# The fourth state addition of a Mamba scan: from a GpSimd tensor operation to an adding DMA

## The chip, the core and the metric

One core of a Trainium2 chip runs the whole program. The metric is device microseconds for one execution. Times in the text are microseconds (us) unless marked ns. PE is TensorE, PEld its weight loads, DVE VectorE, ACT ScalarE, POOL GpSimd, SP SyncE.

## The reference, cut to what matters

The program is a decoder layer: a Mamba mixer, a quantised product with a context matrix, and a quantised gated feed-forward, each added to the residual. The change is in the mixer's state recurrence, on 2 sequences of 512 tokens, with 2048 channels and 16 states:

```python
def step(state, xs):
    d_t, B_t, C_t, u_t = xs
    dA = jnp.exp(d_t[..., None] * A)
    state = dA * state + (d_t * u_t)[..., None] * B_t[:, None, :]
    y_t = jnp.einsum('bdn,bn->bd', state, C_t)
    return (state, y_t)
...
y = jnp.swapaxes(ys, 0, 1) + u * D_param
y = y * jax.nn.silu(gate)
return y @ W_out.T
```

So y of a channel and a token is a sum over 16 states n of state times C.

## The kernel before

The mixer runs in 8 groups G (`NG`; 2 sequences by 4 groups of 512 channels). A group has 16 steps, one for each state n, numbered s = 16 G + n over the program. All are unrolled, and the order on each engine is the order in which the code is written. One step takes:

- POOL, `times_b` (L770): 4 products of 128x512, delta times u times B, into `hbuf[s % 4]`. They are issued one step ahead: in its iteration s, POOL makes the products of step s + 1.
- ACT, `decay` (L661): 4 exponentials into two PSUM banks.
- DVE, `scan` (L931): 4 scans over 512 tokens, one for each 128 channels, in place in `hbuf`.
- PE, `turn_state` (L499): for each of 4 tiles t of 128 tokens, four 128x128 transposes into a PSUM bank `turn[t % 2]`, so that tokens lie on partitions and C is a scalar of the partition.
- The addition over the states, `acc += turn * C`: DVE does it for tiles 0 to 2 in one instruction (`add_states`, L942 for n = 0, L945 after that). For tile 3 (`ZT`) it is split wherever n is at least 1: ACT writes turn times C to `part[k % 2]` (`scaled_state`, L671), and POOL adds `part` to `acc` (`add_part`, L789). k counts these additions, 15 in a group and 120 in all. This one is the fourth accumulation.

POOL's iteration s is: the 4 products of step s + 1, then `add_part(s - 2)`, then in the first steps of a group one product of the finished group with its gate (`gated`, L796, steps 2 to 5), and later in a group one product delta times u of the next group (`times_u`, L778). ACT may write `part[k % 2]` when addition k - 2 is done. POOL starts addition k when ACT has written part k and addition k - 1 is done. When a group's additions are all done, PE turns `acc` back (`turn_y`, L508, one 128-channel block in each of the steps 0 to 3 of the next group), DVE adds u times D (`sum_y`, L923), POOL multiplies by the gate, and SP stores the result (L282). PE reaches the first `turn_y` behind the `turn_state` of step 0, and behind it in PE's queue stands the `turn_state` of step 1. At the very end of the mixer the last group's `turn_y` stands behind 16 chunks of the output projection (`wout_last`, L538).

SP's queue holds, in program order, the loads of B rows (L266), of projection weights (L248, which wait for PE to free a ring of two), of gate weights (L272), and the stores of y. At a group's start ACT applies the silu of the gate, with an activation table load before it and one behind it (`silu_gate`, L682 and L683).

Of the kernel before, what the change touches and what calls it, by code (L numbers as in the profile page):

```python
# [9 lines left out]
ALU = mybir.AluOpType  # L10
# [8 lines left out]
D, N, R, TAPS = 2048, 16, 64, 4  # L19
# [22 lines left out]
def mixer(nc, keep, x, wu, wg, chan, wxT, wdtT, lnw, woutT, u_dram, bt_dram, yT_dram, attn_dram):  # L42
# [10 lines left out]
    with ctx:  # L53
        def sb(name, shape, dt=F32):
            return ctx.enter_context(nc.sbuf_tensor(name, shape, dt))

        def sem(name):
            return ctx.enter_context(nc.semaphore(name))
# [15 lines left out]
        acc = sb("acc", [P, 2, TT, GD * P])  # L74
        part = sb("part", [P, 2, GD * P])
# [99 lines left out]
        part_added = sem("part_added")  # L175
# [15 lines left out]
        def u_steps(G):  # L191
            return 1 if G == GROUPS - 1 else 2
# [20 lines left out]
        def bank_turn(G, m, tt):  # L213
            return N * TT * G + TT * m + tt + 1

        ZT = TT - 1
# [4 lines left out]
        def mac(s, tt):  # L221
            G, n = s // N, s % N
            return (TT * N - N + 1) * G + (TT + ZT * (n - 1) if n else 0) + tt + 1

        def moved_count(s):
            return (N - 1) * (s // N) + s % N
# [157 lines left out]
        def _(pe):  # L384
# [33 lines left out]
            def take_m(user):  # L418
                if m_at[user] >= 1:
                    kind, G, *j = m_users[m_at[user] - 1]  # L420
                    if kind == "ssm":
                        pe.wait_ge(ssm_added, G + 1)
                    elif kind == "dt":
                        pe.wait_ge(delta_done, GD * G + j[0] + 1)
                    else:
                        pe.wait_ge(y_sum, GD * G + j[0] + 1)
# [75 lines left out]
            def turn_y(G, j):  # L502
                take_m(("y", G, j))
                if j == 0:
                    pe.wait_ge(mac_done, mac(N * G + N - 1, ZT - 1))
                    pe.wait_ge(part_added, (N - 1) * (G + 1))
                for t in range(TT):
                    last = pe.transpose(bank_m[:, t * P:t * P + P], acc[:, G % 2, t, j * P:j * P + P], ident[:, :])  # L508
                last.then_inc(y_turned, 1)
# [54 lines left out]
            for G in range(NG):  # L564
                b, g = G // GROUPS, G % GROUPS
                for n in range(N):
                    for t in range(TT):
                        turn_state(G, n, t)
                        if b == 0 and n < GD * u_steps(G):
                            per = KC // u_steps(G)  # L570
                            k = per * (n % u_steps(G))
# [16 lines left out]
            for j in range(GD):  # L588
                turn_y(NG - 1, j)
# [4 lines left out]
        def _(act):  # L594
# [69 lines left out]
            def scaled_state(s):  # L664
                G, n = s // N, s % N
                k = moved_count(s)
                act.wait_ge(turned, bank_turn(G, n, ZT))
                if k >= 3:
                    act.wait_ge(part_added, k - 2)
                c = R + N + n  # L670
                act.activation(part[:, k % 2, :], turn[ZT % 2][:, :], ACT.Copy,  # L671
                               scale=pn[:, G // GROUPS, ZT, c:c + 1]).then_inc(part_done, 1)
# [41 lines left out]
            for G in range(NG):  # L714
                b, g = G // GROUPS, G % GROUPS
                for n in range(N):
                    s = N * G + n
# [15 lines left out]
                    if s >= 1 and moved(s - 1, ZT):  # L733
                        scaled_state(s - 1)
# [14 lines left out]
                    for j in gate_copies(G, n):  # L749
                        gate_copy(G, j)  # L750
            scaled_state(STEPS - 1)
            for j in gate_copies(NG - 1, N):
                gate_copy(NG - 1, j)
# [5 lines left out]
        def _(pool):  # L759
# [21 lines left out]
            def add_part(s):  # L781
                k = moved_count(s)
                pool.wait_ge(part_done, k)
                if s % N == 1:
                    pool.wait_ge(mac_done, mac(s - 1, ZT))
                else:
                    pool.wait_ge(part_added, k - 1)
                a = acc[:, s // N % 2, ZT, :]
                pool.tensor_tensor(a, a, part[:, k % 2, :], ALU.add).then_inc(part_added, 1)  # L789

            def gated(G, j):
                i = GD * G + j
# [25 lines left out]
            for G in range(NG):  # L818
                b, g = G // GROUPS, G % GROUPS
                for n in range(N):  # L820
                    s = N * G + n
                    if s + 1 < STEPS:
                        for j in range(GD):
                            times_b(s + 1, j)
                    if s >= 2 and moved(s - 2, ZT):
                        add_part(s - 2)
                    if G == GROUPS - 1 and n == RMS_AT:
                        rms(1)
                    if G >= 1 and 2 <= n < 2 + GD:
                        gated(G - 1, n - 2)  # L830
                    for j in delta_chunks(G, n - 3):
                        times_u(G + 1, j)
            for s in (STEPS - 2, STEPS - 1):
                add_part(s)
# [1165 lines left out]
```

## Time and profile before

| | |
|---|---|
| median of 3 runs | 1770.86 us (1770.48 to 1774.33) |
| the profiled execution's own time | 1774.07 us |
| its span in the trace | 1772.3 us |
| DVE busy | 1386.7 us, 78% of the span |
| POOL busy | 969.1 us, 55% |
| the mixer's steps | from 186 to 1178 us of the span |

The profile lists for each group of instructions its busy time, the mean of one, and the idle time of its engine just before them with what ended it. A row of the timeline is a start, a duration, the engine, the line, the operation with output and input, how many instructions were merged in it, and in brackets the idle time before it and who ended that.

### The profile page before, as it was taken

The numbers are of one execution on the slowest core, as the hardware profiler recorded it, in microseconds if no ns is written. First come the engines' busy times: TensorE is split into PE (matmuls) and PEld (weight loads), VectorE is DVE, ScalarE is ACT, GpSimd is POOL, SyncE is SP. The second block draws the span as 40 slices with busy tenths as digits, with TensorE's granted clock in tenths as the row PEclk, the third lists the DMA queues.
The fourth block names the chain that finished last, engine by engine and source line by source line (L and its number), as shares of the span: only waits on it lengthen the run. The fifth ranks groups of instructions, "written<-read, shape, count | busy, mean of one in ns | idle before, by whom it ended". The sixth has DMA issues, their size and how long they took to land. (4 is left out here: it accounts for less than half of the span.)

```text
span 1772.3 us, 18711 instructions
## 1 busy us (share of the span) xinstructions
PE 1453.4 (82%) x5879; PEld 774.0 (44%) x5912; DVE 1386.7 (78%) x1748; ACT 847.9 (48%) x1213; POOL 969.1 (55%) x793
## 2 busy tenths in 40 slices
PE   5999578778789877688888887888999379999788
PEld 3444334444444444444444444443444255555333
DVE  4423899989989999999999898953674658888684
ACT  1212556565566446566465565532322467878200
POOL 0000979879779778898988898930000012222530
PEclk8999788989989989679999899998999689999889
DMA  4343221431321321324616516626520234352004
GB/s 152 95 150 128 85 72 54 129 107 36 129 102 58 107 73 41 102 66 160 220 48 213 176 64 212 238 101 231 201 69 27 74 137 178 127 183 92 24 0 166
DMA packets 73676, 205.15 MB, mean 116 GB/s; under 512 B 6800, under 2 KB 24336, under 8 KB 68784
## 3 DMA queue, kind: packets, MB, share of 16 engines
q1 hardware_dynamic: 70416, 188.29, 31.4%
q10 hardware_dynamic: 3168, 15.73, 2.4%
q8 instruction: 46, 0.75, 0.2%
q14 instruction: 46, 0.38, 0.1%
HBM read 176.66 MB, written 27.33 MB: 115 GB/s over the span
## 5 line engine op out<-in xcount | busy, mean ns | idle before, releaser
L931 DVE TENSOR_TENSOR_SCAN hbuf<-decay,hbuf 128x512 f32<-128x512 f32 x512 | 610.7, 1208 | 37.7 <-ACT decay L661 37.7
L661 ACT ACTIVATE decay<-delta,chan_sb 128x512 f32<-128x512 f32 x512 | 350.2, 688 | 414.6 <-DVE hbuf L931 413.7
L499 PE MATMUL turn<-ident,hbuf 128*128 128x128 f32 x2048 | 349.2, 302 | 200.7 <-DVE hbuf L931 164.8
L499 PEld LDWEIGHTS turn<-ident,hbuf 128*128 128x128 f32 x2048 | 262.4, 154 | 478.8 <-DVE hbuf L931 243.0
L945 DVE SCALAR_TENSOR_TENSOR acc<-turn,pn,acc 128x512 f32<-128x512 f32 x360 | 261.9, 728 | 27.5 <-PE turn L499 26.1
L789 POOL TENSOR_TENSOR acc<-acc,part 128x512 f32<-128x512 f32 x120 | 153.1, 1276 | 57.8 <-ACT part L671 57.5
L1793 POOL TENSOR_TENSOR hid<-gs,us 128x512 f32 (+1 forms) x44 | 56.2, 1284 | 194.6 <-ACT gs L1753 181.8
L770 POOL TENSOR_TENSOR hbuf<-wout,sx 128x512 f32<-128x512 f32 x128 | 158.7, 1274 | 0.4 <-POOL wout L778 0.2
L770 POOL TENSOR_TENSOR hbuf<-du,b_more 128x512 f32<-128x512 f32 x128 | 158.9, 1276 | 0.0
L770 POOL TENSOR_TENSOR hbuf<-wout,b_more 128x512 f32<-128x512 f32 x128 | 158.6, 1273 | 0.0
L770 POOL TENSOR_TENSOR hbuf<-du,sx 128x512 f32<-128x512 f32 x128 | 158.5, 1273 | 0.0
L1675 PE MATMUL bank<-codes,wT 128*128 128x512 bf16 (+1 forms) x683 | 153.8, 382 | 1.3 <-ACT wout L1736 0.2
L481 PE MATMUL bank_g<-wout,codes 128*128 128x512 f32 x256 | 136.9, 622 | 0.0
L413 PE MATMUL bank_u<-wout 128*128 128x512 f32 x224 | 118.8, 652 | 0.9 <-DVE wout L858 0.9
L1325 POOL TENSOR_TENSOR rstd<-rstd,mhalf 128x1 f32<-128x1 f32 x16 | 12.9, 807 | 175.4 <-DVE rstd L1364 175.4
L1675 PEld LDWEIGHTS bank<-codes,wT 128*128 128x128 bf16 (+1 forms) x704 | 69.8, 99 | 79.7 <-issue 3.2
L413 PE MATMUL bank_s<-wout 128*128 128x512 f32 x208 | 100.3, 598 | 0.0
L481 PE MATMUL bank_s<-wout,codes 128*128 128x512 f32 x192 | 100.1, 603 | 0.0
L812 POOL TENSOR_TENSOR rs<-rs,mhalf 128x12 f32<-128x12 f32 x2 | 4.5, 2272 | 147.4 <-DVE rs L898 147.4
L671 ACT ACTIVATE part<-turn,pn 128x512 f32<-128x512 f32 x120 | 80.2, 668 | 6.3 <-PE turn L499 6.3
L796 POOL TENSOR_TENSOR y_out<-y_out,gbuf 128x512 f32<-128x512 f32 x32 | 40.6, 1269 | 70.9 <-DVE y_out L923 64.0
L1184 PE MATMUL bank_o<-wout,codes 128*128 128x512 f32 x128 | 58.0, 614 | 3.9 <-PEq L53 3.9
(208 smaller groups left out, 2173.2 us busy)
## 6 DMA issues: line engine op xcount, KB each, us to landing
wout<-in_woutT SPq DMA_DIRECT2D x48, 512.0 KB, 4.2
codes<-in_wg SPq DMA_DIRECT2D x8, 2048.0 KB, 7.7
sx<-bt_scratch SPq DMA_DIRECT2D x64, 256.0 KB, 3.2
b_more<-bt_scratch SPq DMA_DIRECT2D x64, 256.0 KB, 3.4
raw_d<-in_w_down SPq DMA_DIRECT2D x8, 1376.0 KB, 5.7
wout<-in_w_gate SPq DMA_DIRECT2D x21, 512.0 KB, 4.1
wout<-in_w_up SPq DMA_DIRECT2D x21, 512.0 KB, 4.8
wout<-in_wu SPq DMA_DIRECT2D x18, 512.0 KB, 3.5
```

The costliest lines, as they stand in the source:

```text
L413: last = pe.matmul(u_bank(i)[:, :], w_ring[:, i % 2, k * P:k * P + P], xT[:, k, b * L:b * L + L], start=(k == 0), stop=(k == KC - 1))
L481: mm = pe.matmul(gate_bank(G, j)[:, :], wg_buf[:, k, j * P:j * P + P], xT[:, k, b * L:b * L + L], start=(k == 0), stop=(k == KC - 1))
L499: last = pe.transpose(turn[t % 2][:, j * P:j * P + P], hbuf[:, s % 4, j, t * P:t * P + P], ident[:, :])
L661: act.activation(decay_bank[q % 2][:, :], delta[:, G % 2, j, :], ACT.Exp, scale=a_col(GD * (G % GROUPS) + j, n)).then_inc(dA_done, 1)
L671: act.activation(part[:, k % 2, :], turn[ZT % 2][:, :], ACT.Copy, scale=pn[:, G // GROUPS, ZT, c:c + 1]).then_inc(part_done, 1)
L770: pool.tensor_tensor(hbuf[:, s % 4, j, :], du[G % 2][:, j, :], b_row[s % 4], ALU.mult).then_inc(dbu_done, 1)
L789: pool.tensor_tensor(a, a, part[:, k % 2, :], ALU.add).then_inc(part_added, 1)
L931: dve.tensor_tensor_scan(h, decay_bank[q % 2][:, :], h, 0.0, ALU.mult, ALU.add).then_inc(scan_done, 1)
L945: dve.scalar_tensor_tensor(a, state, pn[:, G // GROUPS, t, c:c + 1], a, ALU.mult, ALU.add)\
L1184: last = pe.matmul(bank_o[w % 2][half][:, :], (keep.yT if w < 2 else yT)[:, w % 2, c, :], wout[:, c, half * 512:half * 512 + 512], start=( ...
L1675: last = pe.matmul(banks[b][0:r, :], wT[:, c % 2, m, k, 0:r], keep.codes[:, k, b * L:b * L + L], start=(k == 0), stop=(k == KC - 1))
L1793: pool.tensor_tensor(hid[0:r, bass.ds(c, 1), b * L:b * L + L], gs[0:r, b:b + 1, :], us[0:r, b:b + 1, :], ALU.mult)\
```

## The change

POOL no longer runs the tensor operation of `add_part`. It issues a DMA with an add: the DMA engines read `part` and add it to `acc`, both in SBUF. The DMA counts its semaphore up by 16 when it is complete, so the three waits that count additions are scaled by 16. Nothing else changes; 120 instructions are replaced.

```diff
             def turn_y(G, j):
...
                     pe.wait_ge(mac_done, mac(N * G + N - 1, ZT - 1))
-                    pe.wait_ge(part_added, (N - 1) * (G + 1))
+                    pe.wait_ge(part_added, 16 * (N - 1) * (G + 1))
...
             def scaled_state(s):
...
                 if k >= 3:
-                    act.wait_ge(part_added, k - 2)
+                    act.wait_ge(part_added, 16 * (k - 2))
...
             def add_part(s):
...
                 if s % N == 1:
                     pool.wait_ge(mac_done, mac(s - 1, ZT))
                 else:
-                    pool.wait_ge(part_added, k - 1)
-                a = acc[:, s // N % 2, ZT, :]
-                pool.tensor_tensor(a, a, part[:, k % 2, :], ALU.add).then_inc(part_added, 1)
+                    pool.wait_ge(part_added, 16 * (k - 1))
+                pool.dma_start(acc[:, s // N % 2, ZT, :], part[:, k % 2, :], accum_op=ALU.add).then_inc(part_added, 16)
```

On POOL, in the middle of group 0, two steps stand before the change as follows (`wout` and `du` hold delta times u, `sx` and `b_more` the rows of B):

```order
L770 TENSOR_TENSOR hbuf<-wout,sx 128x512 [waits turned,b_in1]
L770 TENSOR_TENSOR hbuf<-wout,sx 128x512 x3
L789 TENSOR_TENSOR acc<-acc,part 128x512 [waits part_added,part_done]
L778 TENSOR_TENSOR du<-delta,ubuf 128x512 [waits u_in,delta_done]
L770 TENSOR_TENSOR hbuf<-wout,b_more 128x512 [waits turned,b_in2]
```

With the change the same place reads:

```order
L770 TENSOR_TENSOR hbuf<-wout,sx 128x512 [waits turned,b_in1]
L770 TENSOR_TENSOR hbuf<-wout,sx 128x512 x3
L788 DMA acc<-part 128x512 [waits part_added,part_done]
L778 TENSOR_TENSOR du<-delta,ubuf 128x512 [waits u_in,delta_done]
L770 TENSOR_TENSOR hbuf<-wout,b_more 128x512 [waits turned,b_in2]
```

The addition keeps its place and its waits; only its kind is another, and the lines below it move up by one.

## Rows read from the trace of the kernel before

**Rows 1.** The page: costliest groups of instructions, busy, mean, idle before and its releaser.

```profile
L931 DVE TENSOR_TENSOR_SCAN hbuf<-decay,hbuf 128x512 f32<-128x512 f32 x512 | 610.7, 1208 | 37.7 <-ACT decay L661 37.7
...
L789 POOL TENSOR_TENSOR acc<-acc,part 128x512 f32<-128x512 f32 x120 | 153.1, 1276 | 57.8 <-ACT part L671 57.5
```

**Rows 2.** Groups 4, 5: us of PE, PEld, DVE, ACT, POOL; clock, DMA share, GB/s.

```profile
709.50:824.20 114.70, 86.72 (x344) 52.07 (x344) 109.63 (x122) 66.96 (x102) 107.40 (x88) 0.76 0.27 90
824.20:943.60 119.40, 98.33 (x409) 53.52 (x410) 109.76 (x122) 68.60 (x105) 107.39 (x88) 0.97 0.47 155
```

**Rows 3.** Timeline of POOL at the start of group 4 (products of step 64).

```profile
695.52 4.96 POOL L770 TENSOR_TENSOR hbuf<-wout,sx 128x512 f32<-128x512 f32 x4
700.43 1.28 POOL L789 TENSOR_TENSOR acc<-acc,part 128x512 f32<-128x512 f32 x1
...
712.71 1.28 POOL L789 TENSOR_TENSOR acc<-acc,part 128x512 f32<-128x512 f32 x1
```

**Rows 4.** Timeline of DVE there: scans of step 64, then of step 65.

```profile
701.93 2.32 DVE L931 TENSOR_TENSOR_SCAN hbuf<-decay,hbuf 128x512 f32<-128x512 f32 x2
...
716.17 1.22 DVE L931 TENSOR_TENSOR_SCAN hbuf<-decay,hbuf 128x512 f32<-128x512 f32 x1 [3.04 <-ACT decay L661]
```

**Rows 5.** Timeline of PE there.

```profile
714.14 0.88 PE L508 MATMUL bank_m<-ident,acc 128*128 128x128 f32 x4
...
719.22 1.97 PE L499 MATMUL turn<-ident,hbuf 128*128 128x128 f32 x8 [4.20 <-DVE hbuf L931]
```

**Rows 6.** Timeline of POOL, PE and DVE at the start of group 5.

```profile
827.04 1.27 POOL L789 TENSOR_TENSOR acc<-acc,part 128x512 f32<-128x512 f32 x1
...
834.14 1.97 PE L499 MATMUL turn<-ident,hbuf 128*128 128x128 f32 x8 [2.86 <-DVE hbuf L931]
...
839.00 1.26 POOL L796 TENSOR_TENSOR y_out<-y_out,gbuf 128x512 f32<-128x512 f32 x1 [5.78 <-DVE y_out L923]
840.22 4.95 POOL L770 TENSOR_TENSOR hbuf<-du,sx 128x512 f32<-128x512 f32 x4
...
847.71 2.32 DVE L931 TENSOR_TENSOR_SCAN hbuf<-decay,hbuf 128x512 f32<-128x512 f32 x2
```

**Rows 7.** Timeline of ACT, POOL and DVE near the end of group 7.

```profile
1147.94 4.96 POOL L770 TENSOR_TENSOR hbuf<-du,b_more 128x512 f32<-128x512 f32 x4
...
1152.40 0.67 ACT L671 ACTIVATE part<-turn,pn 128x512 f32<-128x512 f32 x1
...
1153.14 1.27 POOL L789 TENSOR_TENSOR acc<-acc,part 128x512 f32<-128x512 f32 x1 [0.24 <-ACT part L671]
...
1156.95 2.33 DVE L931 TENSOR_TENSOR_SCAN hbuf<-decay,hbuf 128x512 f32<-128x512 f32 x2
...
1165.26 0.67 ACT L671 ACTIVATE part<-turn,pn 128x512 f32<-128x512 f32 x1
```

**Rows 8.** The end of the mixer: the last addition and PE's first turn of acc.

```profile
1176.44 1.26 POOL L789 TENSOR_TENSOR acc<-acc,part 128x512 f32<-128x512 f32 x1 [5.14 <-ACT part L671]
...
1191.04 0.60 PE L508 MATMUL bank_m<-ident,acc 128*128 128x128 f32 x4
```

**Rows 9.** DMA issues of the page: KB each, median us from issue to landing.

```profile
codes<-in_wg SPq DMA_DIRECT2D x8, 2048.0 KB, 7.7
sx<-bt_scratch SPq DMA_DIRECT2D x64, 256.0 KB, 3.2
...
yT_scratch<-y_out SPq DMA_DIRECT2D x32, 256.0 KB, 2.3
```

**Rows 10.** Timeline of SP's queue in group 5.

```profile
845.62 2.92 SPq L248 DMA_DIRECT2D wout<-in_woutT  x2
848.58 0.43 SPq L282 DMA_DIRECT2D yT_scratch<-y_out  x1
```

**Rows 11.** Waits for DMAs on PE and DVE, 820 to 1178: total, times, longest.

```profile
PEld bank_u L524 <- DMA wout<-in_woutT: 5.0, 4, 2.7
...
DVE y_out L923 <- DMA yT_scratch<-y_out: 3.1, 3, 1.2
```

## The prediction

> **What bounds the kernel now.** The change touches only the mixer's steps, so I read first the costliest groups of instructions for who waits for whom there. DVE's 512 scans carry 610.7 us, and all of DVE's idle time before them, 37.7 us, was ended by ACT's exponentials, none by POOL, although each scan also needs a product that POOL makes [rows 1]. The 120 additions took POOL 153.1 us, 1276 ns each, and POOL itself stood idle 57.8 us before them for ACT's `part` [rows 1]. The busy times by stretch say the same: in group 4 DVE works 109.63 of 114.70 us and POOL 107.40; in group 5 109.76 and 107.39 of 119.40 [rows 2]. So DVE sets the pace and POOL is a close second. The question is how far ahead POOL runs, which no sum of busy time tells.
>
> The timelines tell it. At its shortest in the loaded groups, the four products of step 64 run on POOL from 695.52 for 4.96 us, so the first is there at 695.52 + 1.24 = 696.76, and its scan is the second of the pair that DVE begins at 701.93, at about 703.1 [rows 3, 4]. POOL leads by 6.3 us. At each group's start it is held back for DVE's `sum_y` (5.78 us at 839.00); the products that follow it, of step 84, have their first ready at 840.22 + 1.24 = 841.46, and its scan is the second of the pair from 847.71, at 848.87: 7.4 us of lead [rows 6]. So from the hold to the next group's start the lead only goes from 7.4 to 6.3 us: POOL and DVE run at nearly the same pace. Late in group 7, step 126's first product is ready at 1149.2 and scanned at 1158.1, a lead of 8.9 [rows 7].
>
> **The change, part by part.** (1) POOL loses 120 tensor operations of 1.276 us [rows 1] and gains 120 DMA issues of c us each. The trace has no DMA issued by POOL, so c has to be bounded. The nearest rows are those of SP's queue: 0.43 us for a store of 256 KB, and 2.92 / 2 = 1.46 us for each of two back-to-back loads [rows 10]. I take c = 1.2, near the upper one, because a bound from another engine's queue says least about the lower end; POOL's work is then unchanged within 0.1 us a step. What would c do to the path? For a shorter c nothing: DVE never waited for POOL, so up to 1.276 - 0.43 = 0.85 us an addition goes into POOL's idle time. For a longer c the lead shrinks by c - 1.276 with each of the 15 additions of a group, and the hold of 5.78 us at the next start takes the lateness up again: at the upper end 15 x (1.46 - 1.28) = 2.7 us of a lead of 6.3. Also nothing.
>
> The Trainium skill ("DMA: Bandwidth & Descriptors", Latency and other measured facts) puts the first byte of a DMA issued by GpSimd at about 1 us and that of one from SP or ACT at about 0.6 us. An estimate of c from that page is thus 1.0 us, which would leave POOL 0.3 us an addition freer than now; the sum would be the same. No run here shows it yet.
>
> (2) The addition now takes time to land, L from the start of the issue, where it took 1.27 us. Bounds: a 256 KB store of `y_out` landed in 2.3 us and a 256 KB load of B rows in 3.2, counted from the issue; the longest median of the rows is 7.7 us, for 2 MB [rows 9]. The addition moves 256 KB but reads `acc` as well as `part`, so I take 4 us, nearest to the 256 KB rows with the second read on top. Three things wait for the landing:
>
> - POOL's next addition, whose turn comes c + 4.96 = 6.2 us after the start of this one at the earliest [rows 7]. L = 4 is hidden; above 6.2 POOL would stand.
> - ACT's write of part k + 2, two steps on. Where steps are shortest, part 123 is written at 1152.40 and its addition starts at 1153.14; part 125 starts at 1165.26, 12.1 us later [rows 7]. Where POOL starts an addition 2 us later than ACT allows, 10 us remain. Hidden.
> - PE's first `turn_y` of each group. This is the tightest. At the end of group 3 the last addition starts at 712.71 and ends at 713.99, and PE begins to turn `acc` at 714.14 [rows 3, 5]: there is no slack before the turn. But behind it PE does nothing until 719.22, for 4.20 us, because DVE's scans of step 65 are late [rows 5], and those are late because ACT's silu and its table loads hold the exponentials back (3.04 us of DVE) [rows 4]. So the turn may start as late as 719.2 - 0.9 = 718.3, 5.6 us after the start of the addition. L = 4 delays PE by 2.8 us inside that gap. At the start of group 5 the addition starts at 827.04 and the next transposes, after a wait for DVE, at 834.14 [rows 6]: 834.1 - 0.9 - 827.0 = 6.2 us are allowed. The other starts have the same pattern and I count them as this one. At the end of the mixer the last addition starts at 1176.44 and its turn at 1191.04, behind the output projection [rows 8]: 14.6 us. All hidden, price 0.
>
> If that cover were gone (c and L both at their upper ends), group 4 pays first: its turn would come 2.7 + 7.7 - 5.6 = 4.8 us late.
>
> (3) The DMA engines get 120 transfers more, 31.5 MB read twice and written once. They are busy 27% of group 4 and 47% of group 5 [rows 2]. If one addition keeps them busy for 2 us, most of the 2.3 us in which a 256 KB store lands [rows 9], a step of 119.40 / 16 = 7.5 us gets 27% more; at 47% they don't fill up. What could be late then are loads that someone waits for now: PE waits 5.0 us for the projection weights and DVE 3.1 us for the store of y, in which the store itself is held in SP's queue behind two weight loads (2.92 us) [rows 10, 11]. These 7 waits are all that a slower landing would lengthen at once (4 and 3 times). Without contention they stay, +0; if each landed a whole half of the 2 us later, that is 7 x 1 = +7. I take +1, near the lower end, since two streams that interleave slow each other only while both are in flight.
>
> (4) The scaled semaphore counts cost nothing; they are the same waits. The sum against the profiled execution: 1774.07 + 0 + 0 + 1 = 1775.1. That execution was 3.2 us above the median of 1770.86, so for a median I predict **1772 us**. About 0.2% (3.5 us) is what a measurement of this kernel can tell from no change.
>
> **The rivals.**
>
> *The issue is long (slower).* If POOL is held for c = 2.3 us, it becomes the bound. The lead of 6.3 us is used up by 15 additions once c exceeds 1.276 + 6.3 / 15 = 1.70 us; this is where it decides. At 2.3 each of groups 4, 5 and 6 pays 15 x 1.02 - 6.3 = 9.0 us, and group 7, with a lead of 8.9 at its end, 6.4 [rows 7]; groups 0 to 3 hold most of POOL's 57.8 us of waits for `part` [rows 1], which take the lateness up. PE's turns, then late too, fall into the same stalls. 3 x 9.0 + 6.4 = +33 is what it may cost, and as steps that got longer give POOL some of it back, I take +30, **1801 us**. For it: no row bounds POOL's issue, and POOL's busy share of 94% in group 4 [rows 2] leaves little. Against it: the nearest rows all lie under 1.5 us. Chance 20%.
>
> *The landing is long (slower).* If L is nearer the 7.7 us of the large loads, POOL's next addition waits up to 1.5 us in a step, which the lead of 6.3 takes up where only some steps have it, and PE's turns come 7.7 - 5.6 = 2.1 us late at the start of group 4 and 1.5 at groups 5 to 7: 2.1 + 3 x 1.5 = 6.6. About +6, **1777 us**; it decides from L = 6.2. For it: two reads and an add in flight, beside 512 KB loads. Against it: 256 KB transfers land in 2.3 to 3.2 us. Chance 12%.
>
> *DVE holds the issue up (slower).* POOL's issue might have to stand back while DVE runs. DVE is busy 95% of group 4 [rows 2]; a wait for the rest of one scan, up to 1.2 us, on top of c = 1.2 gives 2.4, by the sum above 3 x (15 x 1.12 - 6.3) + 7.9 = 39, less the same part, about +35, **1806 us**. Against it: POOL's additions take 1.276 us on average and 1.27 one by one, beside scans throughout [rows 1, 7], so POOL's access to SBUF isn't held by them now. Chance 4%. The Trainium skill ("SBUF — State Buffer", Who interferes with whom) says that descriptors which GpSimd writes are locked out while VectorE is in one of its two-port modes, and lists copies, casts and `tensor_scalar` for these; the scans here are none of these, and no run here shows such a lock.
>
> *POOL's time comes back (faster).* If c is 0.43, POOL is 0.85 us a step earlier, the gate products and their stores may come sooner, and the 3.1 us that DVE waits for stores go [rows 11]: 1771 - 3, **1768 us**; it decides from a gain of 3.5, so only with something more. Against it: the store at 848.58 was held by SP's weight loads, since POOL had finished that product at 840.3 [rows 6, 10]. Chance 8%.
>
> **How the numbers follow.** The forecast (within 0.2%) holds 54%, the three slower rivals 36%, the faster one 8%, and 2% I leave to a gain that I don't see. So faster 0.10, same 0.54, slower 0.36. The range: below, 1767, just under the 1768 of the faster rival; above, the long issue reaches 1801, and I cut at 1800, which leaves half of the long-issue cases and some faster ones out, under 2 in 10. The likeliest case's own range is 1768 to 1775.
>
> **What the changed profile would show.** Right: POOL's busy time in the mixer falls or stays, DVE's idle time still never ends on POOL, the additions land 3 to 5 us after their issue, PE's first turn of each group comes 1 to 3 us later and the next transposes don't, and DVE's busy and idle time from 186 to 1178 stay. Wrong: scans released by POOL's products (c above 1.70), POOL standing before additions for the previous one's landing (L above 6.2), the turn of group 3's `acc` past 718, or PE's waits for projection weights above the 5.0 us of now.

## The result and the profile after

The changed kernel takes 1793.24 us (median of 4 runs, 1783.97 to 1795.16) against 1772.59 us (4 runs, 1770.48 to 1775.28) of the kernel before beside it: a ratio of 1.0105 with a 95% interval of 1.0066 to 1.0144. That is slower by about 20 us, outside the likeliest case and inside the range. The profiled execution took 1794.01 us.

Its page, first part 1 (busy us of each engine), then the new queue (packets, MB, share of the 16 DMA engines), then the costliest groups (busy us, mean ns of one | idle before and its releaser), then the DMA issues (KB each, median us to landing):

```profile
PE 1460.3 (81%) x5912; PEld 776.3 (43%) x5912; DVE 1391.1 (78%) x1748; ACT 848.3 (47%) x1213; POOL 924.8 (52%) x793
...
q0 software_dynamic: 17280, 31.46, 10.0%
...
L930 DVE TENSOR_TENSOR_SCAN hbuf<-decay,hbuf 128x512 f32<-128x512 f32 x512 | 612.0, 1212 | 39.4 <-ACT decay L661 39.3
...
L944 DVE SCALAR_TENSOR_TENSOR acc<-turn,pn,acc 128x512 f32<-128x512 f32 x360 | 263.2, 731 | 43.0 <-PE turn L499 41.7
L788 POOL DMA_DIRECT2D acc<-part x120 | 109.6, 913 | 107.5 <-ACT part L671 62.0
...
acc<-part POOLq DMA_DIRECT2D x120, 256.0 KB, 4.7
wout<-in_woutT SPq DMA_DIRECT2D x48, 512.0 KB, 4.8
codes<-in_wg SPq DMA_DIRECT2D x8, 2048.0 KB, 9.2
```

Compared with [rows 1] and [rows 9]: the scans are as long as before and still wait only for ACT's `decay`, so POOL, busy 924.8 us, is nowhere the bound. DVE's new idle time lies in front of its additions (L944). There it waits 41.7 us for PE's `turn`; it was 26.1 us. PE is late, and the waits of the mixer say for what (total us, times, longest):

```profile
DVE acc L944 <- PE turn L499: 41.7, 41, 4.6
DVE hbuf L930 <- ACT decay L661: 39.3, 33, 3.2
...
PE bank_m L508 <- DMA acc<-part: 28.9, 7, 7.1
...
POOL acc L788 <- DMA acc<-part: 27.1, 10, 5.4
...
PE bank_u L524 <- DMA wout<-in_woutT: 8.8, 7, 3.4
...
DVE y_out L922 <- DMA yT_scratch<-y_out: 5.0, 4, 2.1
```

PE waits 28.9 us in seven places for an adding DMA to land. These are the first `turn_y` of groups 1 to 7: 2.67, 3.91, 0.94, 7.13, 3.73, 4.72 and 5.78 us. PE's waits for the projection weights went from 4.1 to 8.8 us, DVE's for the store of y from 3.1 to 5.0. POOL's own 27.1 us for landings release no scan, but some of them make a group's last addition late, as the second stretch below shows.

The start of group 4 in the timeline (start, length, idle before and its releaser), which answers to [rows 3 to 5]:

```profile
713.07 0.33 SPq L272 DMA_DIRECT2D codes<-in_wg  x1
...
716.42 1.23 POOL L788 DMA_DIRECT2D acc<-part  x1
...
720.96 1.22 DVE L930 TENSOR_TENSOR_SCAN hbuf<-decay,hbuf 128x512 f32<-128x512 f32 x1 [3.04 <-ACT decay L661]
...
725.77 1.09 PE L508 MATMUL bank_m<-ident,acc 128*128 128x128 f32 x4 [7.13 <-DMA acc<-part]
...
726.65 1.70 PE L499 MATMUL turn<-ident,hbuf 128*128 128x128 f32 x7
727.75 0.75 DVE L944 SCALAR_TENSOR_TENSOR acc<-turn,pn,acc 128x512 f32<-128x512 f32 x1 [2.02 <-PE turn L499]
```

The addition is issued 3.35 us behind SP's load of 2 MB of gate weights (`codes<-in_wg`), and both are then in flight. It lands 9.2 us later. PE's queue is in order, so the transposes of the state behind `turn_y` (L499), whose scan began at 720.96 and took 1.22 us, begin at 726.65, and DVE stands 2.02 us for them. The landing of this addition, as the profile gives it for line L788 there:

```profile
DMA to landing us min/median/max: 9.2/9.2/9.2
```

The median of all 120 is 4.7 us (3.3 to 10.9). The last additions of groups 0 to 6, on which the seven waits above stand, took 3.3, 7.6, 7.9, 9.2, 6.8, 6.6 and 7.7 us; from group 1 on each of them flies beside the 2 MB load.

But the landing of the last addition is not all that PE waits for. POOL may not issue it before the addition ahead of it has landed. At the start of group 6 (POOL after, then the landing of the addition issued at 953.15, then POOL before):

```profile
953.15 0.88 POOL L788 DMA_DIRECT2D acc<-part  x1 [0.62 <-DMA acc<-part]
...
960.83 0.88 POOL L788 DMA_DIRECT2D acc<-part  x1 [1.84 <-PE turn L499]
```
```profile
DMA to landing us min/median/max: 7.1/7.1/7.1
```
```profile
940.01 1.29 POOL L789 TENSOR_TENSOR acc<-acc,part 128x512 f32<-128x512 f32 x1
...
946.14 1.29 POOL L789 TENSOR_TENSOR acc<-acc,part 128x512 f32<-128x512 f32 x1
```

Issues that were 6.13 us apart are now 7.68 apart. The first of the two lands at 960.30 and POOL issues the next 0.54 us later, with its products done at 958.99 and ACT's `part` at 957.79; the profile puts the 1.84 us down to PE, for which `add_part` does not wait here. The same holds for the first addition of each pair at the starts of groups 1, 5 and 7: it lands after 10.9, 6.5 and 7.0 us, and the last one is issued 0.54 us behind. At group 1 this is the whole reason for PE's wait of 2.67 us, since the last addition itself lands in 3.3 us; the one ahead of it, issued at 309.00, is 0.3 us behind the 2 MB load. So at groups 1, 5, 6 and 7 PE's turn stands behind two landings in a row.

The second path is in group 5, where the projection weights are loaded (after, then PE before):

```profile
884.48 3.47 SPq L248 DMA_DIRECT2D wout<-in_woutT  x2
...
893.18 2.08 PE L524 MATMUL bank_u<-wout 128*128 128x512 f32 x2 [3.40 <-DMA wout<-in_woutT]
...
897.86 0.75 DVE L944 SCALAR_TENSOR_TENSOR acc<-turn,pn,acc 128x512 f32<-128x512 f32 x1 [4.59 <-PE turn L499]
```
```profile
881.04 1.23 PE L524 MATMUL bank_u<-wout 128*128 128x512 f32 x2 [1.25 <-DMA wout<-in_woutT]
```

PE waits 3.40 us for a load that is used 8.7 us after its issue began; before, the same one was issued at 874.36 and its product ran at 881.04, 6.7 us behind. DVE stands 4.59 us for the transposes behind it. With the wait comes a lower clock: PE's granted clock falls to half (the 1.2 GHz level) while PE stands and stays there from 891.24 to 898.06, 6.8 us instead of 3.4 before. Just behind the wait the same two products take 2.08 us instead of 1.23, and over the whole step the granted clock is 0.71 instead of 0.81. In step 7 of group 7, where PE now waits 1.22 us for weights, it is 0.81 instead of 1.00 and the step takes 8.97 us instead of 6.43.

The load shares the DMA engines with more than before. The stretches of groups 4 and 5 (busy us of PE, PEld, DVE, ACT, POOL; clock, DMA share, GB/s), from scan to scan; [rows 2] are groups 4 and 5 of before, cut some 6 us later:

```profile
707.70:825.60 117.90, 86.05 (x342) 51.20 (x340) 110.12 (x123) 66.89 (x101) 102.05 (x89) 0.75 0.44 106
825.60:949.80 124.20, 100.92 (x408) 54.11 (x408) 109.86 (x123) 68.31 (x104) 101.54 (x89) 0.95 0.62 180
```

DVE's work is the same as before, the stretches are longer (groups 4 and 5 took 114.70 and 119.10 us cut in the same way), and the DMA share of groups 4 to 7 is 0.44, 0.62, 0.61 and 0.73, up by 15 to 21 points from 0.23, 0.47, 0.45 and 0.56.

**Where the time went, by steps.** A step is the time from its first scan to the next step's. From the first step's first scan to the last step's it takes 22.8 us longer than before. Of that, 7.7 us are in step 2 of groups 1 to 7, the step whose scans follow the late `turn_y`; 10.0 us in steps 4 to 8 of groups 5 to 7, in which the previous group's output is projected with the loaded weights; 2.5 us in step 9 of group 3; and 2.6 us elsewhere. In this table each kernel's profiled execution is compared with that of the kernel before.

| kernel | step 2, groups 1-7 | steps 4-8, groups 5-7 | step 9, group 3 | to the last step |
|---|---|---|---|---|
| changed kernel | +7.7 | +10.0 | +2.5 | +22.8 |
| last addition a tensor operation | +0.5 | +6.4 | +2.5 | +9.1 |
| 32 of 512 columns | -0.2 | -1.3 | +2.5 | +0.9 |
| kernel before, more traffic | 0.0 | +4.5 | 0.0 | +4.2 |
| turn one step later | -4.8 | +11.1 | +2.5 | +11.8 |
| gate load later | +0.3 | +25.7 | +2.5 | +28.5 |
| gate load later, kernel before | -0.2 | +18.2 | 0.0 | +20.6 |
| products wait, kernel before | 0.0 | -1.9 | -1.9 | -6.4 |
| products wait | +5.6 | +5.5 | -2.8 | +8.8 |

A profile is one execution, and the changed kernel's runs spread over 11 us. The last row shows what that means: that kernel differs from the changed one in a single step of group 3, and still its second column reads 5.5 instead of 10.0. So differences of up to 4 or 5 us between cells say little, and the cells don't add up to a ratio; the ratios of the many runs stand with each experiment.

### The profile page after: what moved, and what is told of

It reads as the page before. It is cut to its first block and busy times, and to the rows that moved or that the text cites. A ratio compares the mean times of both kernels' runs of the same rounds, so it can differ in the third digit from the quotient of the medians.

```text
span 1792.2 us, 18744 instructions
## 1 busy us (share of the span) xinstructions
PE 1460.3 (81%) x5912; PEld 776.3 (43%) x5912; DVE 1391.1 (78%) x1748; ACT 848.3 (47%) x1213; POOL 924.8 (52%) x793
## 3 DMA queue, kind: packets, MB, share of 16 engines
q0 software_dynamic: 17280, 31.46, 10.0%
## 5 line engine op out<-in xcount | busy, mean ns | idle before, releaser
L499 PE MATMUL turn<-ident,hbuf 128*128 128x128 f32 x2048 | 347.8, 301 | 178.9 <-DVE hbuf L930 144.4
L499 PEld LDWEIGHTS turn<-ident,hbuf 128*128 128x128 f32 x2048 | 264.6, 154 | 457.1 <-DVE hbuf L930 220.0
L944 DVE SCALAR_TENSOR_TENSOR acc<-turn,pn,acc 128x512 f32<-128x512 f32 x360 | 263.2, 731 | 43.0 <-PE turn L499 41.7
L788 POOL DMA_DIRECT2D acc<-part x120 | 109.6, 913 | 107.5 <-ACT part L671 62.0
L770 POOL TENSOR_TENSOR hbuf<-wout,b_more 128x512 f32<-128x512 f32 x128 | 164.5, 1461 | 0.0
L770 POOL TENSOR_TENSOR hbuf<-du,b_more 128x512 f32<-128x512 f32 x128 | 163.8, 1440 | 0.0
L770 POOL TENSOR_TENSOR hbuf<-du,sx 128x512 f32<-128x512 f32 x128 | 163.1, 1420 | 0.0
L770 POOL TENSOR_TENSOR hbuf<-wout,sx 128x512 f32<-128x512 f32 x128 | 162.6, 1399 | 0.4 <-POOL wout L778 0.2
L1674 PE MATMUL bank<-codes,wT 128*128 128x512 bf16 (+1 forms) x704 | 159.0, 385 | 0.0
L413 PE MATMUL bank_u<-wout 128*128 128x512 f32 x224 | 117.2, 644 | 0.9 <-DVE wout L857 0.9
L413 PE MATMUL bank_s<-wout 128*128 128x512 f32 x208 | 105.3, 623 | 0.0
L1324 POOL TENSOR_TENSOR rstd<-rstd,mhalf 128x1 f32<-128x1 f32 x16 | 12.9, 806 | 174.3 <-DVE rstd L1363 174.3
L524 PE MATMUL bank_u<-wout 128*128 128x512 f32 x96 | 57.5, 684 | 8.9 <-DMA wout<-in_woutT 8.8
```

Source lines behind the costliest of these rows:

```text
L413: last = pe.matmul(u_bank(i)[:, :], w_ring[:, i % 2, k * P:k * P + P], xT[:, k, b * L:b * L + L], start=(k == 0), stop=(k == KC - 1))
L499: last = pe.transpose(turn[t % 2][:, j * P:j * P + P], hbuf[:, s % 4, j, t * P:t * P + P], ident[:, :])
L524: last = pe.matmul(bank[:, :], yT_view[c], w_ring[:, q % 2, half * 512:half * 512 + 512], start=(c == 0), stop=(c == DC - 1))
L770: pool.tensor_tensor(hbuf[:, s % 4, j, :], du[G % 2][:, j, :], b_row[s % 4], ALU.mult).then_inc(dbu_done, 1)
L788: pool.dma_start(acc[:, s // N % 2, ZT, :], part[:, k % 2, :], accum_op=ALU.add).then_inc(part_added, 16)
L944: dve.scalar_tensor_tensor(a, state, pn[:, G // GROUPS, t, c:c + 1], a, ALU.mult, ALU.add)\
```

## The experiments

Theory 1: the time is lost where PE's queue stands before a group's first turn, because the last addition's landing is slow beside the gate-weight load. The main rivals: the additions' traffic, which delays loads that others wait for, and the issue on POOL.

**1. The last addition of each group stays a tensor operation.** The other 112 are adding DMAs; an existing semaphore counts the tensor ones, and the waits are adapted to it. Against the kernel before:

```
...
                 a = acc[:, s // N % 2, ZT, :]
-                pool.tensor_tensor(a, a, part[:, k % 2, :], ALU.add).then_inc(part_added, 1)
+                if s % N == N - 1:
+                    pool.tensor_tensor(a, a, part[:, k % 2, :], ALU.add).then_inc(rstd_done, 1)
+                else:
+                    pool.dma_start(a, part[:, k % 2, :], accum_op=ALU.add).then_inc(part_added, 16)
```

> The changed kernel, but the 15th and last addition of each group (n = 15) is the tensor operation again; the other 14 stay adding DMAs. Theory 1 (the cost is PE's wait for the landing of a group's last addition, 28.9 us in 7 waits, before the first turn of acc): these waits go, and with them the long steps n = 2 of groups 4 to 7; the kernel takes back 8 to 12 of the 20 us, ratio to before 1.004 to 1.006. Theory 2 (the cost is the DMA traffic, which delays loads that PE waits for): only 8 of 120 DMAs are gone, ratio stays 1.010 to 1.011.

Measured: 1782.14 us against 1773.22, ratio 1.0047 (1.0029 to 1.0065). Of the seven waits of PE at `turn_y` two are left, 0.51 and 3.59 us, the second because the tensor operation itself stands for the addition ahead of it. At the start of group 4 there is none:

```profile
712.99 1.78 POOL L793 TENSOR_TENSOR acc<-acc,part 128x512 f32<-128x512 f32 x1
...
715.40 1.06 PE L509 MATMUL bank_m<-ident,acc 128*128 128x128 f32 x4
...
720.53 1.97 PE L499 MATMUL turn<-ident,hbuf 128*128 128x128 f32 x8 [4.07 <-DVE hbuf L937]
```

The idle time before L499 is for DVE again, as in [rows 5]. Eight DMAs of 120 carry about half of the loss. What remains are PE's waits for weights, as long as in the changed kernel:

```profile
PE bank_u L525 <- DMA wout<-in_woutT: 9.8, 7, 3.5
```

**2. The DMA adds 32 of 512 columns.** The kernel leaves out 480 columns of each of these additions; issue, semaphores and their places are those of the changed kernel.

```
-    pool.dma_start(acc[:, s // N % 2, ZT, :], part[:, k % 2, :], accum_op=ALU.add)
+    pool.dma_start(acc[:, s // N % 2, ZT, 0:32], part[:, k % 2, 0:32], accum_op=ALU.add)
```

> The changed kernel with each DMA adding 32 of the 512 columns (the other 480 columns of the fourth tile's part are left out of the sum), so the issue, its place and all waits stay, and the bytes fall by 16. Theory 1: the landing falls from 4.7 us to some 2.5 to 3, which is inside the limit of 5.6 to 6.2 us after the issue; ratio 1.000 to 1.003. Theory 2: the traffic is gone, ratio 1.000 to 1.003, and PE's waits for projection weights fall from 8.8 to about 4 us. If the cost were GpSimd's issue of the DMA itself, it would stay at 1.010.

Measured: 1774.54 us, ratio 1.0006 (0.9991 to 1.0021). The queue, the issue's row, PE's waits:

```profile
q0 software_dynamic: 17280, 1.97, 2.1%
...
L788 POOL DMA_DIRECT2D acc<-part x120 | 111.3, 927 | 88.9 <-ACT part L671 68.3
```
```profile
PE bank_u L524 <- DMA wout<-in_woutT: 4.2, 3, 2.1
PE bank_m L508 <- DMA acc<-part: 4.2, 3, 2.7
```

With the issue unchanged (927 ns against 913) the loss is gone. So neither POOL's issue nor the DMA's place in the program costs anything that the runs can tell (the interval ends at 1.0021); the bytes do, by landing and by traffic, which this experiment takes away together. The median landing is 3.5 us (2.1 to 9.5) and the groups' last ones take 5.2 to 7 us from group 1 on, about what theory 1 allows.

**3. The kernel before with the traffic alone.** From step 1 of each group on, SP issues two plain stores of 184 KB from SBUF in each step, which nobody waits for on a compute engine.

```
...
+    if n >= 1:
+        i = (N - 1) * G + n - 1
+        sp.wait_ge(x_in[0], 16 + 32 * i)
+        sp.dma_start(dump_dram[0], chan_sb[:, :]).then_inc(x_in[0], 16)
+        sp.dma_start(dump_dram[1], chan_sb[:, :]).then_inc(x_in[0], 16)
...
```

> The kernel before, with the tensor operation, and in each step n = 1 to 15 two plain DMAs of 184 KB from SBUF to a scratch in HBM, issued by SP, for which no engine but SP (one step later) waits. It moves 368 KB a step, the adding DMA 256 KB read twice and written once. Theory 1: ratio within 0.2% of 1. Theory 2: ratio 1.004 to 1.010, with PE's waits for projection weights at 8 us or more and longer steps at the same places as in the changed kernel (step 9 of group 3, step 8 of group 5, step 7 of group 7).

Measured: 1776.76 us, ratio 1.0014 (1.0001 to 1.0028).

```profile
PE bank_u L530 <- DMA wout<-in_woutT: 6.1, 5, 2.8
```
```profile
wout<-in_woutT SPq DMA_DIRECT2D x48, 512.0 KB, 4.7
codes<-in_wg SPq DMA_DIRECT2D x8, 2048.0 KB, 9.1
```

The landings of the loads are those of the changed kernel (4.8 and 9.2 us), and the waits for weights rose from 4.1 to 6.1. Traffic alone costs 0.14%, hardly clear of noise, and the range expected of theory 2 is missed. The profile has +4.5 us in the steps where weights are loaded, but not at the places that were named: step 9 of group 3 is unchanged and step 8 of group 5 grew by 0.4 us, where the changed kernel has 3.0. These stores take SP's time and not POOL's queue, and 7.3% of the DMA engines' time instead of 10.0%, so their price stands only roughly for that of the adding DMAs.

**4. The turn one step later.** `turn_y` and the sum, gate and store behind it come one step later, with POOL's first addition of a group waiting for the turn of that buffer.

```
...
-    if G >= 1 and n < GD:
-        turn_y(G - 1, n)
+    if G >= 1 and 1 <= n < 1 + GD:
+        turn_y(G - 1, n - 1)
...
```

> The changed kernel, all 120 adding DMAs, with the turns of the finished group's acc, their sums, gates and stores one step later each (turns in steps 1 to 4 instead of 0 to 3). The landing then has a whole step more, about 7 us. Theory 1: PE no longer waits for landings, ratio 1.003 to 1.006, like the run with the last addition as a tensor operation. Theory 2: 1.010 or more. What the shift costs by itself is open and has to be seen with the kernel before.

Measured: 1780.36 us, ratio 1.0036 (1.0022 to 1.0051). No `turn_y` waits for a landing any more (at group 4 it runs at 724.42, 12.9 us after the addition's issue at 711.55), and step 2 is even shorter than before. PE's waits for weights stay (8.7 us). What the shift costs or gives by itself was not measured: step 2 gained 4.8 us by it, and the stores of y come later. The kernel without waits at the turn is again near 1.004, with that reservation.

**5 and 6. The gate-weight load two steps later**, in the changed kernel and in the kernel before.

```
-    if n == 1 and G >= 1:
+    if n == 3 and G >= 1:
```

> The changed kernel with one move: SP issues the 2 MB load of gate weights in step 3 of a group instead of step 1, so that the group's last adding DMA, issued in step 1, no longer flies beside it. Theory 1 as sharpened by the trace (an addition lands in 3.3 to 5 us, but in 7 to 9 us beside that load, which SP issues about 3 us ahead of it, and only this makes PE stand): landing of the last additions 4.5 to 5.5 us, PE's wait for them from 28.9 us to under 10, ratio 1.002 to 1.005. If the long landing at a group's start has another cause (the number of DMAs in GpSimd's queue, say), the landing stays at 7 to 9 us and the ratio at 1.010.

> The kernel before with the same move of the gate-weight load. No engine waits for that load or beside it there: ratio within 0.2% of 1, so that e6's gain is not the move's own. If the move itself helps, 0.997 or less, and e6 has to be read against it.

Measured: 1800.55 us against 1771.70, ratio 1.0169 (1.0142 to 1.0196); the control 1789.66 us, ratio 1.0107 (1.0082 to 1.0133). That the move itself is neutral was wrong: in the control DVE waits 20.1 us for the stores of y and PE 14.7 us for projection weights, since the 2 MB now fly beside these. The range expected of theory 1 was missed with it. But against its own control the adding DMA costs 1.0169 / 1.0107 = 1.0061 instead of 1.0105. The landings in front of the turn, counted from the first group's, are 4.1, 3.9, 4.0, 5.2, 6.4, 5.5 and 6.0 us, and the start of group 4 and the waits show what is left:

```profile
719.47 1.09 PE L508 MATMUL bank_m<-ident,acc 128*128 128x128 f32 x4 [3.19 <-DMA acc<-part]
720.67 0.43 SPq L272 DMA_DIRECT2D codes<-in_wg  x1
```
```profile
PE bank_u L524 <- DMA wout<-in_woutT: 21.3, 7, 5.5
...
PE bank_m L508 <- DMA acc<-part: 12.6, 4, 3.5
```

Step 2 of each group but the last is back at its old length (7.11 us in group 4 instead of 9.23). So at groups 2 to 4 what makes the last landing slow is the load beside it: the same DMA at the same place takes 3.9, 4.0 and 5.2 us instead of 7.6, 7.9 and 9.2 when the load is not in flight. At groups 5 to 7, where projection weights are loaded too, it falls only from 6.8, 6.6 and 7.7 to 6.4, 5.5 and 6.0, and the addition ahead of it still lands in 6.5 to 6.9 us.

**7 to 10. Can the freed time of POOL be used?** In groups 4 to 6 the addition of tile 2 goes from DVE to the adding DMA too, as one DMA of 512 KB for both tiles. ACT scales tile 2 as well.

```
...
+        def two(s):
+            return s % N >= 1 and 4 <= s // N <= 6
...
+                if two(s):
+                    pool.dma_start(acc[:, s // N % 2, ZT - 1:TT, :], cbuf[:, 2 * (k % 2):2 * (k % 2) + 2, :],
+                                   accum_op=ALU.add).then_inc(part_added, 16)
...
```

The first has the later gate load of experiment 5 and this for 45 steps; the second the same in steps 8 to 15 alone (`and s % N >= 8`).

> e6, and in groups 4 to 6 the third tile is moved as well: ACT scales tiles 2 and 3 into a free 8 KB buffer and one DMA adds both (512 KB), which costs GpSimd the same 0.6 us as one. DVE does 2 instead of 3 additions in 45 steps, 45 x 0.65 = 29 us less. If DVE is what bounds these groups, the steps of 7.1 us fall to about 6.5 and the ratio to 0.988 to 0.993. If PE with its waits for weights and the landings is the bound there (DMA engines 62% busy now, some 12% more then), the gain is lost, ratio 0.999 to 1.010.

> e8 with the third tile moved only in steps 8 to 15 of groups 4 to 6, where PE has no projection chunks and the DMA engines are freer: 24 additions of DVE, 24 x 0.65 = 16 us at most. DVE bound there: ratio 0.993 to 0.997. Traffic or PE bound: as e6.

Measured: 1831.62 us, ratio 1.0352 (1.0324 to 1.0381), and 1821.84 us, 1.0293 (1.0267 to 1.0319). Both lie above either range that was expected. Steps 10 to 13 of group 5 took 7.3 to 8.4 us instead of 6.8 to 7.1: ACT scaled tile 2 late, and PE's next transposes need its bank (36.9 us of waits of PE for this scaling in the first of the two). The next two scale tile 2 right behind the fourth `decay` and leave the gate load in its place: `scaled_state(s - 1, [ZT - 1])` ahead of the old call with `[ZT]`. The second of them has it in steps 8 to 15 alone, and the products' wait of experiment 11.

> The changed kernel with the load of gate weights where it was, the third tile moved in groups 4 to 6 as in e8, and ACT scaling the third tile right after the exponentials of chunk 3, one place earlier, so that PE's next turn does not wait for both scalings (36.9 us of PE's waits in e8). If the order on ACT was what lost DVE's 29 us in e8, the steps 8 to 15 of groups 4 to 6 fall from 7.9 us to under 6.8 and the ratio is 0.995 to 1.005. If the 512 KB landing (6.1 us against a step of about 6.5) and PE's clock and weights bound them, ratio 1.010 to 1.025.

> e10 with the third tile moved only in steps 8 to 15 of groups 4 to 6, and the wait of e12. If the scaling's place was the loss, the late steps gain 24 x 0.65 = 16 us at most and the ratio is 0.997 to 1.003, the best of the kernels with adding DMAs; if not, 1.010 to 1.020.

Measured: 1823.05 us, ratio 1.0296 (1.0278 to 1.0314), and 1811.10 us, 1.0212 (1.0194 to 1.0229). These too lie above the ranges that were expected, the second only just. The quiet steps of group 5 now alternate between 6.39 and 7.40 us, where before they took 7.06 and 6.81, so a pair is hardly shorter. The starts of the groups pay most of the loss (step 2 of groups 1 to 7 takes 28.2 us more in the first of the two, of 45.2), here at group 6 with POOL's last two additions:

```profile
963.97 0.88 POOL L812 DMA_DIRECT2D acc<-wout  x1 [0.95 <-PE turn L515]
...
964.53 0.33 SPq L288 DMA_DIRECT2D codes<-in_wg  x1
...
978.36 0.88 POOL L812 DMA_DIRECT2D acc<-wout  x1 [8.51 <-DMA acc<-wout]
...
983.52 1.09 PE L524 MATMUL bank_m<-ident,acc 128*128 128x128 f32 x4 [11.57 <-DMA acc<-wout]
```
```profile
PE bank_m L524 <- DMA acc<-wout: 32.8, 3, 11.6
```

There are three such waits, 9.62, 11.57 and 11.59 us, and step 2 of groups 5 to 7 takes 15.1 to 16.3 us instead of 7.1. The last addition is not what is slow here: it lands in 5.0 us. The one ahead of it, in flight with the 2 MB load, takes 13.8, and POOL stands 8.51 us before it may issue the last. So it is theory 1 by way of the addition before the last.

**11 and 12. Products that wait for the normalisation**, in the kernel before and in the changed one. Step 9 of group 3 grew by 2.5 us in every kernel with adding DMAs that has not this wait, the narrow one too. There DVE normalises `pn` in four tensor operations with both inputs in SBUF (start, length; count at the end). The row of three holds one of 128x256, whose shape it shows, and two of 128x64:

```profile
652.19 7.07 DVE L904 TENSOR_TENSOR pn<-pn,rs 128x256 f32<-128x256 f32 x3
...
653.12 0.85 POOL L788 DMA_DIRECT2D acc<-part  x1
653.77 5.14 POOL L770 TENSOR_TENSOR hbuf<-du,b_more 128x512 f32<-128x512 f32 x4
659.29 0.56 DVE L907 TENSOR_TENSOR pn<-pn,lnw_sb 128x384 f32<-128x384 f32 x1
```

Before, the first three took 3.63 us together and the fourth 1.52, beside the end of one set of POOL's products, its addition and the next products:

```profile
650.47 3.63 DVE L905 TENSOR_TENSOR pn<-pn,rs 128x256 f32<-128x256 f32 x3
```

One by one the three took 1.21, 1.17 and 1.18 us there, and 1.26, 5.52 and 0.22 in the changed kernel, where the second starts at 653.48, during the DMA issue, and ends with the last of the four products. The theory is that the two engines get in each other's way, and that with the shorter issue POOL's products lie over more of DVE's time. The edit holds the products of that one step back:

```
+    if G == GROUPS - 1 and n == NORM_AT + 1:
+        pool.wait_ge(pn_done, BATCH)
```

> The kernel before with one wait more: in step 10 of group 3 GpSimd starts its four products only when DVE's normalisation (four tensor operations with both inputs in SBUF) is done. Theory P (such DVE operations and GpSimd's products take turns at SBUF: 3.63 + 1.52 us beside products, 0.56 us for the fourth one alone in the changed kernel): step 9 of group 3 falls from 11.54 us to 9 to 10, at no cost since GpSimd leads by over 12 us there; 1.5 to 2.5 us of 1772, ratio 0.998 to 1.000, to be read from the step. If the length has another cause, the step stays at 11.5.

> The changed kernel with the same wait. Theory P: the 14.0 us of step 9 of group 3 (2.5 above before) fall to 10 to 12, and the ratio from 1.0105 to 1.008 to 1.010. Otherwise 14.0 stays.

Measured: the kernel before with the wait 1769.68 us against 1771.81, ratio 0.9991 (0.9980 to 1.0002), no difference that can be told; the changed kernel with it 1786.72 us, 1.0091 (1.0073 to 1.0109). In the latter the same operations, with the four products held back until they are done:

```profile
651.83 1.76 DVE L906 TENSOR_TENSOR pn<-pn,rs 128x256 f32<-128x256 f32 x3
...
653.63 0.56 DVE L909 TENSOR_TENSOR pn<-pn,lnw_sb 128x384 f32<-128x384 f32 x1
...
654.28 4.94 POOL L770 TENSOR_TENSOR hbuf<-du,b_more 128x512 f32<-128x512 f32 x4 [0.67 <-DVE pn L909]
```

The step takes 8.70 us, where it took 14.01 in the changed kernel and 11.54 in the one before (9.63 there with the wait). So in the profiles this small part of the loss, 2.5 us, comes of POOL's products beside DVE's operations and not of the adding DMA itself. The runs can't tell it: against its own control the changed kernel with the wait costs 1.0091 / 0.9991 = 1.0100, with an interval that holds the 1.0105 without it.

## Where the prediction was right and where it failed

The time of 1793.24 us lies inside the range of 1767 to 1800, and that is luck. The forecast was 1772, the likeliest case ended at 1775, and the range reached 1800 only for the sake of the long issue, which experiment 2 refutes. Three of the four signs named for being wrong came: POOL stood before additions for the landing of the one before, the turn of group 3's `acc` came at 725.77, and PEld waits 11.0 us for projection weights instead of 5.0 (PE's own row reads 8.8 instead of 4.1).

- **What bounds the kernel: right.** DVE sets the pace and POOL leads it; no scan was released by a product.
- **Step (1), the issue: right in its effect, off in its size.** I took c = 1.2 us. From an issue's start to POOL's next instruction it is 0.6 us (653.12 to 653.77 above; 759.01 to 759.62 elsewhere), though the issue's own row is longer (0.82 to 1.48, mean 0.913). It lies inside my bounds of 0.43 to 1.46. The first product behind it starts under it and the four take 5.14 us instead of 4.96, so POOL gains some 0.4 to 0.5 us an addition; its busy time in group 4 is 102.05 us instead of 107.40. As forecast for a short c, this bought nothing. The Trainium skill ("DMA: Bandwidth & Descriptors", Latency and other measured facts), whose first-byte figure I turned into an estimate of 1.0 us, gives a latency; what the row shows of POOL's time is less.
- **Step (2), the landing: this is the step that failed.** L = 4 us was near the median of 4.7. But I used one value for all places and priced it at 0 at PE's first turn, where the landings are 6.6 to 9.2 us in the loaded groups. At group 4 the landing is 3.6 us past the deadline of 5.6, and step 2 grew by 2.1 us, after a gap of 7.13 us of which 4.20 had been idle before too. What I missed stands in my own rows: the 2 MB load of [rows 9] is issued at each group's start, and it flies beside the one addition that PE waits for.
- **Also in step (2), POOL's next addition.** I called it hidden up to a landing of 6.2 us, and even in the rival gave it to POOL's lead. The lead covers the products and not the additions themselves: each waits for the landing of the one before, and the last one hands its delay on to PE. Before, the last addition was issued 2.4 us behind the first scan of step 1 at groups 5 to 7, and 6.2 us more were allowed, 8.6 in all. Now it is issued 3.0, 4.2 and 4.1 us behind that scan and has landed 9.8, 10.8 and 11.8 behind it; step 2 grew by 0.0, 2.1 and 2.9 us. ACT's `part` was hidden as said. (The 2.8 us by which L = 4 was to delay PE are 4 - 1.28 = 2.7, which changes nothing.)
- **Step (3), the traffic: right in kind, too small.** I took +1 of 0 to +7. PE's waits for weights rose by 4.7 us, and the steps around them by 10.0. Experiment 3 puts the traffic alone at 0.14% in its runs and 4.2 us in its profile; experiment 1 keeps 6.4 us in those steps with the turns on time. Some of the difference between 4.7 and 10.0 is PE's lower clock behind the waits (in the two steps above PE is busy for 7.53 us instead of 6.68 and for 6.94 instead of 5.25) and DVE's longer waits for the store of y. Whether the late turns add to it is open: the kernel of experiment 12 has them too, and reads 5.5.
- **Step (4), the semaphores: right**, nothing in experiment 2.
- **The rivals.** "The landing is long" named the mechanism and the point of decision (6.2 us), and gave it 12% and 6 us. It took 7.7 us for the upper end; the measured ones reach 9.3 for a group's last addition and 10.9 among all. Step 2 costs 7.7 us in the profile, near that 6, but by other parts: nothing at group 5, and 0.9 us at group 1, which it did not count. What made it 20 are the steps of the weights, where my term was +1, and the 2.5 us of normalisation, which no case of mine had. The long issue and DVE's hold are refuted by experiment 2, and POOL's freed time came back nowhere: in none of the ten kernels with adding DMAs was it a gain.

The sum by runs: 1.05% in all. Making the last addition a tensor operation, or the turn a step later, removes 0.58% or 0.69% (1.0047 and 1.0036); taking the load away, by the two kernels with a later load, 0.44%. Of the rest, about 0.4%, traffic made by plain stores accounts for 0.14%, and the normalisation for 2.5 us in the profile, which would be 0.14% and which the runs can't tell from nothing. The interval of 1.0105 is +-0.39%, so these shares are rough. That what remains is traffic too is not shown, and what the later turn of experiment 4 does by itself stays open.

## What to carry to other kernels

A transfer put in place of an instruction has to be priced at the one place where an in-order queue stands for it, with what else is in flight there, not with the median of its kind. Where each transfer waits for the one before, the landing of that one belongs to the price too; the lead of the issuing engine doesn't cover it. A freed engine that already runs ahead buys nothing, while the bytes are paid by whoever waits for the next load. Moving the big load out of the way only helps if nobody waits for a smaller transfer at its new place: here it cost 1% by itself.

## What the runs showed of the hardware

- **An adding DMA of 256 KB from SBUF to SBUF** lands in 3.3 us at best, 4.7 in the median, 6.6 to 9.2 at groups 2 to 7 beside a 2 MB load issued 2.7 to 5.4 us before, 10.9 where it was issued 0.3 us behind that load, and takes 17,280 / 120 = 144 packets and 10.0% x 1792 / 120 = 1.5 us of all 16 DMA engines. With a sixteenth of the bytes it still lands in 2.1 at best and 3.5 in the median, and the queue's share is 2.1% instead of 10.0%. Where POOL waited for a landing, its next issue began 0.54 us after it. The Trainium skill ("DMA: Bandwidth & Descriptors", Anatomy of one DMA — SWDGE (gpsimd) path) fits 2.0 us plus the bytes over 436e3 (in us) to a DMA that GpSimd issues, an estimate of 2.6 us for 256 KB; this one adds and is slower, 3.3 at best, and the measurement decides.
- **Transfers in flight together slow each other, whoever issued them.** The gate-weight load went from 7.7 to 9.2 us beside POOL's additions and to 9.1 beside SP's own stores, and group 4's addition from 5.2 to 9.2 beside it. The Trainium skill ("DMA: Bandwidth & Descriptors", Issuing engines are not separate DMA queues) says that all DMAs run on the same 16 engines and interleave, whoever started them; the traces agree.
- **DVE and POOL in SBUF.** Three operations with two SBUF inputs (one of 128x256, two of 128x64) take 1.76 us beside the end of one product and a DMA issue, 3.63 beside products, POOL's addition and products again, and 7.07 beside a product, a DMA issue and four products. One of 128x64 takes 0.22 us with POOL's tensor operations away, 1.17 to 1.18 beside one, and 5.52 in the one place where it began just ahead of four products without a gap. The Trainium skill ("SBUF — State Buffer", Who interferes with whom) says that a VectorE instruction with two SBUF inputs contends with a GpSimd instruction that reads SBUF; this agrees. That a shorter instruction on POOL made a step on DVE longer fits it: without the products beside them the operations take 2.69 us in the kernel before and 1.76 in the changed one.
